# Prologue chunks in halves, the mix sum as one product, the mix result split earlier, the router on one copy of x

## The edit

- Chunks 3, 5 and 7 are loaded, rounded, subtracted and multiplied in halves, too (`HALVED`). On VectorE the cast of the edges moves behind chunk 1, the first mix scores behind chunk 3, and the count's other tiles (`cneg`, `pick`, `b1s`) behind chunk 8.
- The mix sums: VectorE multiplies the attention (a broadcast over 64 columns) into queries or keys (`mix_weigh`), and one product with the ones tile (`total`) sums over the nodes into all partitions. The table of the first sum's factors has 128 rows now (`wkb`). The mask and its making on GpSimd go; four of the prologue's constants instead of six are waited for. `keep_busy` calls with 25 products go, one with 4 comes.
- Head 0's exponential stands ahead of chunk 10's rounding on ScalarE.
- The mix result's transposes, copies and split stand ahead of the last head's diagonal on TensorE (`src_spread(7, 8)`), of its exponential on ScalarE, and of chunk 28's low part on VectorE; the residual's add of the queries goes into the last step of the loop.
- The router multiplies one fp32 copy of x (`xTf`, two copies by ScalarE) in place of both parts.

The diff, cut to its core:

```diff
@@ -59,6 +59,7 @@
...
+HALVED = (0, 1, 2, 3, 5, 7)
@@ -329,33 +331,34 @@
...
             load_halves(0)
+            load_halves(1)
...
-            load_halves(1)
+            load_halves(2)
+            sp.dma_start(pa[:, 0:D], wqb_d).then_inc(wq_in, 16)
+            load_halves(3)
...
             sp.dma_start(small[:], small_d).then_inc(small_in, 16)
-            sp.dma_start(pa[:, 0:D], wqb_d).then_inc(wq_in, 16)
-            sp.dma_start(wkm, wk_d).then_inc(wk_in, 16)
-            load_halves(2)
+            load_halves(5)
+            sp.dma_start(wkb, wk_d).then_inc(wk_in, 16)
...
-            for c in range(3, R):
-                load(c, c)
...
+                load_halves(c) if c in HALVED else load(c, c)
@@ -396,20 +399,15 @@
...
-            ch.link(nc.gpsimd.memset(hm, 0.0))
+            ch.link(nc.gpsimd.memset(mhalf, -0.5))
...
-            nc.gpsimd.affine_select(out=hm.rearrange("p (h c) -> p h c", c=64),
-                                    in_=hm.rearrange("p (h c) -> p h c", c=64),
-                                    compare_op=ALU.not_equal, fill=1.0, base=0,
-                                    pattern=[[-1, 12], [0, 64]], channel_multiplier=1).then_inc(consts, 1)
...
-            pool.wait_ge(consts, 6)
+            pool.wait_ge(consts, 4)
@@ -498,39 +496,47 @@
...
-                act.wait_ge(landed[c] if half else first_in[c], 16)
-                copy(whi[:, c, halves2[half]], raw[:, c, halves2[half]], hi_ready if half else first_hi)
+                if half:
+                    act.wait_ge(landed[c % R], landed_at(c))
+                else:
+                    act.wait_ge(first_in[c], 16)
+                    wait(act, used, c - S + 1)
+                copy(whi[:, c % S, halves2[half]], raw[:, c % R, halves2[half]], hi_ready if half else first_hi)
...
-            for c in (1, 2):
-                hi_half(c, 0)
-                hi_half(c, 1)
+            hi_halves(1)
+            hi_halves(2)
             qkv_copy(0, 0)
-            his(3)
+            hi_halves(3)
             qkv_copy(1, 1)
             his(4)
             qkv_copy(2, 2)
+            hi_halves(5)
             mix_softmax(2)
-            his(5)
             qkv_copy(3, 3)
+            his(6)
...
-            his(6)
             qkv_copy(4, 7)
-            his(7)
+            hi_halves(7)
...
             h_copy(0, 0, 1, used, 7)
             hT_copy(0)
             mix_softmax(6)
             his(9)
+            act.wait_ge(mix_pe, 5)
+            copy(mixa, ps[:, 5, 256:268], mix_act)
             h_copy(1, 1, 0, used, 8)
-            act.wait_ge(mix_pe, 6)
-            copy(mixa, ps[:, 5, 256:268], mix_act)
+            soft_exp(1)
             his(10)
-            soft_exp(1)
             h_copy(1, 1, 1, used, 9)
             AT_copy(1)
@@ -560,13 +566,13 @@
...
+            act.wait_ge(mix_pe, 7)
+            copy(xTh[:].rearrange("p b n -> p (b n)")[:, 0:512], ps[:, 7, :], mix_act)
+            copy(xTh[:].rearrange("p b n -> p (b n)")[:, 512:768], ps[:, 1, 0:256], mix_act)
             soft_exp(8)
             AT_copy(8)
...
-            act.wait_ge(mix_pe, 9)
-            copy(xTh[:].rearrange("p b n -> p (b n)")[:, 0:512], ps[:, 7, :], mix_act)
-            copy(xTh[:].rearrange("p b n -> p (b n)")[:, 512:768], ps[:, 4, 256:512], mix_act)
             o_hi(8, 1, o6_used)
@@ -579,6 +585,9 @@
...
             xT_hi(2)
+            for half in range(2):
+                act.wait_ge(xTl_ready, 3 + half)
+                copy(xTf[:, half * HALF:(half + 1) * HALF], ps[:, 2 + half, 0:HALF], xf0_ready)
             his(34)
@@ -774,74 +783,82 @@
...
-            dve.wait_ge(edges_in, 32)
-            dve.wait_ge(consts, 6)
-            link(V.tensor_copy(edg, edg.bitcast(I32)))
...
-                dve.wait_ge(hi_ready if half else first_hi, c + 1)
+                dve.wait_ge(hi_ready if half else first_hi, c + 1 if half else HALVED.index(c) + 1)
...
             lo_half(0, 0)
             xT_lo(1)
             lo_half(0, 1)
+            lo_halves(1)
+            dve.wait_ge(edges_in, 32)
+            dve.wait_ge(consts, 4)
+            link(V.tensor_copy(edg, edg.bitcast(I32)))
             for i in range(2):
                 V.tensor_tensor(soh[i], *onehot_of(8 * i), ALU.is_equal).then_inc(onehots, 1)
-            lo_half(1, 0)
-            lo_half(1, 1)
+            lo_halves(2)
             for i in range(2):
                 V.tensor_tensor(doh[i], *onehot_of(16 + 8 * i), ALU.is_equal).then_inc(onehots, 1)
-            lo_half(2, 0)
-            lo_half(2, 1)
+            lo_halves(3)
...
+            def mix_weigh(n_act, t):
+
+                dve.wait_ge(mix_act, n_act)
+                return V.tensor_tensor(by_head(xn[:]), by_head(t), mixa.unsqueeze(2).broadcast_to([P, 12, 64]), ALU.mult)
...
+            link(V.tensor_tensor(xn[:], qkv[:, 0:D], pa[:, 0:D], ALU.mult))
+            head_scores()
             dve.wait_ge(count_out, 1)
-            link(V.tensor_tensor(cnt[:], ps[:, 4, 0:P], ident[:], ALU.add))
+            V.tensor_tensor(cnt[:], ps[:, 4, 0:P], ident[:], ALU.add).then_inc(cnt_ready, 1)
+            dve.wait_ge(cnt_ready, 1)
+            los(4)
+            mix_max(1)
+            mix_norm(1)
+            lo_halves(5)
+            link(mix_weigh(2, qkv[:, 0:D]))
+            dve.wait_ge(wk_in, 16)
+            V.tensor_tensor(xn[:], xn[:], wkb, ALU.mult).then_inc(mix_dve, 1)
+            los(6)
+            lo_halves(7)
+            dve.wait_ge(qkv_copied, 4)
+            dve.wait_ge(mix_pe, 3)
+            link(V.tensor_tensor(halves(xn[:]), ps[:, 5:7, 0:HALF], halves(qkv[:, D:2 * D]), ALU.mult))
+            head_scores()
+            los(8)
...
-            dve.wait_ge(wk_in, 16)
-            link(V.tensor_tensor(wkm, wkm, hm, ALU.mult))
...
-            los(3)
-            mix_max(1)
-            mix_norm(1)
-            los(4)
-            los(5)
-            los(6)
-
-            dve.wait_ge(mix_pe, 3)
-            V.tensor_tensor(halves(gqm[0:12, :]), ps[0:12, 5:7, 0:HALF], halves(wkm), ALU.mult).then_inc(mix_dve, 1)
-            los(7)
-            dve.wait_ge(qkv_copied, 3)
-            dve.wait_ge(mix_pe, 4)
-            link(V.tensor_tensor(halves(xn[:]), ps[:, 5:7, 0:HALF], halves(qkv[:, D:2 * D]), ALU.mult))
-            head_scores()
-            los(8)
@@ -874,17 +891,15 @@
...
-            mix_max(5)
+            alpha_diag(0)
+            mix_max(4)
             mix_norm(3)
-            alpha_diag(0)
             los(9)
             scores(1, ps[:, 4, P:2 * P], zt1, al[:, 1:2])
+            mix_weigh(4, qkv[:, D:2 * D]).then_inc(mix_dve, 1)
             weights(1, zt1)
-
-            dve.wait_ge(mix_pe, 7)
-            V.tensor_tensor(halves(gqm[0:12, :]), ps[0:12, 5:7, 0:HALF], halves(hm), ALU.mult).then_inc(mix_dve, 1)
             los(10)
-            dve.wait_ge(mix_pe, 8)
+            dve.wait_ge(mix_pe, 6)
             dve.wait_ge(qkv_copied, 5)
             V.tensor_tensor(halves(qkv[:, 2 * D:3 * D]), ps[:, 5:7, 0:HALF], halves(qkv[:, 2 * D:3 * D]),
...
+                else:
+                    V.tensor_tensor(xres[:], xres[:], qkv[:, 0:D], ALU.add)
@@ -917,17 +934,16 @@
...
+            dve.wait_ge(mix_act, 6)
+            V.tensor_tensor(xTl[:].rearrange("p b n -> p (b n)")[:, 0:512], ps[:, 7, :],
+                            xTh[:].rearrange("p b n -> p (b n)")[:, 0:512].bitcast(F32), ALU.subtract)
+            V.tensor_tensor(xTl[:].rearrange("p b n -> p (b n)")[:, 512:768], ps[:, 1, 0:256],
+                            xTh[:].rearrange("p b n -> p (b n)")[:, 512:768].bitcast(F32), ALU.subtract).then_inc(mix_dve, 1)
             los(28)
             los(29)
             elu(8)
...
             o_lo(8)
             los(30)
-            V.tensor_tensor(xres[:], xres[:], qkv[:, 0:D], ALU.add)
@@ -1196,9 +1212,9 @@
...
-                    if c < 3 and t == 0:
-                        pe.wait_ge(first_lo, c + 1)
-                    elif t == 0 or c < 3 and t == 3:
+                    if c in HALVED and t == 0:
+                        pe.wait_ge(first_lo, HALVED.index(c) + 1)
+                    elif t == 0 or c in HALVED and t == 3:
                         ready(c)
@@ -1240,19 +1256,11 @@
...
-            def weigh(v, t):
-
-                pe.wait_ge(mix_act, v)
-                for half in range(2):
-                    ins = mm(ps[0:12, 5 + half, 0:HALF], mixa, t[:, half * HALF:(half + 1) * HALF], start=True, stop=True)
-                ins.then_inc(mix_pe, 1)
-
-            def spread(v):
+            def total(v):
 
                 pe.wait_ge(mix_dve, v)
                 for half in range(2):
-                    ins = mm(ps[:, 5 + half, 0:HALF], ones[0:12, :], gqm[0:12, half * HALF:(half + 1) * HALF],
-                             start=True, stop=True)
+                    ins = mm(ps[:, 5 + half, 0:HALF], ones[:], xn[:, half * HALF:(half + 1) * HALF], start=True, stop=True)
                 ins.then_inc(mix_pe, 1)
@@ -1302,42 +1310,38 @@
...
```

(41 more changed lines are left out.)

48 lines of the change are left out of this document (23 added, 25 removed).

## The computation

```python
xn = _layernorm(x, axis=-1)
x = x + _L0_gnn_ref(xn, edge_index, ...) + _L0_mix_ref(xn[None], ...)[0]
x = x + _L0_ffn_ref(_layernorm(x, axis=-1)[None], ...)[0]
```

## The kernel as it stood

| what | value |
|---|---|
| time, median of 3 runs | 673.83 us (673.37 to 674.31) |
| profiled execution | 673.28 us, its span 671.3 us |
| busy share of the span | TensorE 96%, VectorE 79%, ScalarE 63%, GpSimd 1% |
| DMA traffic | 196.15 MB, mean 292 GB/s |
| granted clock, mean; 70 to 105 us; 216 to 230 us | 0.989; 1.00; 0.88 |

### Profiler output for the unedited kernel

The page is one execution under the profiler, slowest core; times in us unless marked ns, Lnnn a source line. Parts: engine busy times, 40 slices in busy tenths (PEclk is TensorE's granted clock), DMA queues, the critical chain, the costliest instruction groups (busy, mean ns, idle before and its releaser), DMA issues.

```text
span 671.3 us, 9714 instructions
## 1 busy us (share of the span) xinstructions
PE 644.5 (96%) x3712; PEld 548.9 (82%) x3712; DVE 532.4 (79%) x489; ACT 420.9 (63%) x339; POOL 9.2 (1%) x19
## 2 busy tenths in 40 slices
PE   5799999999989999999999999999999999999897
PEld 4577899999986898888888888888888888896664
DVE  5977677777678798888888888888988986666764
ACT  4555777777654677776676777667667772361453
POOL 2000000000000000000000000000000000010000
PEclk8999999999989899999999999999999999999999
DMA  9996577685474699999999999999999996465000
GB/s 350 414 380 278 189 282 280 266 321 218 151 290 176 251 384 362 360 365 359 356 367 368 374 346 370 373 349 362 375 353 353 385 385 260 153 236 219 1 2 24
DMA packets 20215, 196.15 MB, mean 292 GB/s; under 512 B 2513, under 2 KB 2897, under 8 KB 5218
## 3 DMA queue, kind: packets, MB, share of 16 engines
q1 hardware_dynamic: 20194, 195.85, 75.8%
HBM read 195.45 MB, written 0.39 MB: 292 GB/s over the span
## 4 chain that ended last, share of the span: by engine, by line
PE 80%; DVE 9%; ACT 5%; issue 3%; DMA 2%; SPq 0%; POOL 0%; ACTq 0%
PE ps L1168 21%; PE ps L1169 20%; PE ps L1170 20%; ACT whi L434 3%; PE ps L1493 3%; DVE wlo L723 2%; PE ps L1428 2%; PE ps L1284 2%; DVE wlo L785 2%; PE ps L1600 1%; PE ps L1295 1%; PE ps L1617 1%; PE ps L1608 1%; DMA raw<-stream_d 1%; PE ps L1223 1%
## 5 line engine op out<-in xcount | busy, mean ns | idle before, releaser
L723 DVE TENSOR_TENSOR wlo<-raw,whi 128x3072 fp32r<-128x3072 f32 x110 | 362.5, 3297 | 59.5 <-ACT whi L434 58.8
L434 ACT ACTIVATE whi<-raw 128x3072 fp32r<-128x3072 f32 x110 | 299.8, 2726 | 62.2 <-PE ps L1170 60.5
L1168 PE MATMUL ps<-whi,xTh 128*128 128x512 f32 (+2 forms) x470 | 185.5, 395 | 8.7 <-DVE wlo L723 3.0
L1169 PE MATMUL ps<-wlo,xTh 128*128 128x512 f32 (+2 forms) x470 | 180.5, 384 | 0.0
L1170 PE MATMUL ps<-whi,xTl 128*128 128x512 f32 (+2 forms) x470 | 179.9, 383 | 0.0
L1168 PEld LDWEIGHTS ps<-whi,xTh 128*128 128x128 f32 x470 | 89.7, 191 | 27.2 <-DVE wlo L785 3.6
L1170 PEld LDWEIGHTS ps<-whi,xTl 128*128 128x128 f32 x470 | 90.0, 191 | 18.5
L1168 PE MATMUL ps<-whi,oTh 128*128 128x384 f32 x304 | 103.4, 340 | 0.5 <-DVE oTl L875 0.5
L1169 PEld LDWEIGHTS ps<-wlo,xTh 128*128 128x128 f32 x470 | 90.0, 191 | 15.4
L1169 PE MATMUL ps<-wlo,oTh 128*128 128x384 f32 x304 | 102.3, 336 | 0.0
L1170 PE MATMUL ps<-whi,oTl 128*128 128x384 f32 x304 | 102.1, 336 | 0.0
(11 more groups left out here) (273 smaller groups left out, 545.5 us busy)
## 6 DMA issues: line engine op xcount, KB each, us to landing
raw<-stream_d SPq DMA_DIRECT2D x114, 1536.0 KB, 8.2
raw<-stream_d SPq DMA_DIRECT2D x12, 768.0 KB, 8.7
raw<-stream_d SPq DMA_DIRECT2D x1, 1472.5 KB, 5.9
raw<-stream_d SPq DMA_DIRECT2D x1, 1280.0 KB, 7.6
qkv<-w_d SPq DMA_DIRECT2D x1, 1024.0 KB, 6.7
pa<-ga_d SPq DMA_DIRECT2D x1, 512.0 KB, 9.0
qkv<-wsm_d SPq DMA_DIRECT2D x1, 512.0 KB, 9.8
xres<-x_in_d SPq DMA_DIRECT2D x1, 384.0 KB, 3.0
```

Of the source, the lines that this page charges most:

```text
L434: nc.scalar.activation(whi[:, k % S, 0:n], raw[:, k % R, 0:n], ACT.Copy).then_inc(hi_ready, 1)
L723: V.tensor_tensor(wlo[:, k % S, 0:n], raw[:, k % R, 0:n], whi[:, k % S, 0:n].bitcast(F32), ALU.subtract).then_inc(lo_ready, 1)
L1168: mm(out, sh, wh, start=first, stop=False, skip_group_check=shared)
L1169: mm(out, sh, wl, start=False, stop=False, skip_group_check=shared)
```

## Measured

The edit saved 1.5% of the run time.

The changed kernel takes **663.71 us** (median of 4 runs, 662.85 to 664.53) where the kernel before takes 674.07 beside it (673.37 to 675.03): ratio 0.9845, 95% interval 0.9827 to 0.9864. That is 10.4 us less; the forecast was 665.7 us, its range 662.9 to 668.8. The profiled execution of the changed kernel took 664.53 us, its span is 662.6 us (671.3 before).

A forecast was written before the change was run, and what follows sets the result against it. TensorE was taken as the bound in expert layers and head loop, with gains where it waits or runs at half clock: prologue 4.4, last head 1.8, router 1.9, together 8.1 us, giving 665.7 us, range 662.9 to 668.8.

The forecast's parts named there:

- What bounds it: Expert layers and steady head loop: TensorE always busy, so an earlier start moves the end by as much.
- A, VectorE's part: Prologue: VectorE's waits fall from 8.4 to about 3.5 us; head 0's weights end at 57.5 instead of 62.99 us.
- 8.45 us: Prologue: time at which VectorE's first low part starts, when ScalarE's first half is done.
- A, TensorE's part: Prologue: TensorE stands still about 4.2 us, then half clock; aggregate at 61.9 us, 4.4 us earlier (3.4 to 5.6).
- Rival 1: Prologue: TensorE keeps full clock over the 4.2 us wait, gain 5.4 us, total 664.7 us; chance 0.15.
- B = 1.8: End of last head: early mix result removes the split's wait; 1.8 us gained, 0.8 with half clock, 2.0 at most.
- Rival 2: End of last head: half clock there too, gain only 0.8 us, total 666.7 us; chance 0.13.
- C = 1.9: Router: 12 products at 1.3 us, full clock behind them; chunk 35 starts 1.9 us earlier (1.3 to 2.9).
- Rival 3: Expert layers: transfers hide the earlier start; if the last chunk sets the end, 673.8 us; chance 0.06.
- Rival 4: Head loop: without fillers, half clock returns at each of six steps' waits, 1.6 us each; slower, 675.3 to 682; chance 0.05.
- The seven waits and 11 us: Whole kernel, mostly prologue: by the skill page's rule all seven waits found would be paid, some 11 us.
- The total: Whole kernel: 8.1 us off the profiled 673.28 gives 665.2; median 0.55 above, 665.7 us; forecast's chance 0.57.

The follow-up runs named there:

- the first profile: First profiled execution of the changed kernel, nothing further changed: 664.53 us, span 662.6 us; the median of its 4 runs is 663.71 us.
- the kernel with whole chunks: Chunks 3, 5 and 7 loaded, rounded, subtracted and multiplied whole again, against the changed kernel: 667.74 us, ratio 0.9917 to the kernel before.
- one rounding moved: ScalarE's rounding of chunk 9 put ahead of the second softmax's exponential, against the changed kernel: 661.72 us, ratio 0.9813 to the kernel before.
- the kernel before again: The kernel before, unchanged, profiled once more to see which half-clock stretches recur; no time is given, only its stretches.
- the changed kernel again: The changed kernel, nothing altered, profiled once more: 666.02 us (2 runs), ratio 0.9887 to the kernel before.

## Review

### Why the prediction was right, and where it was not

- **What bounds it:** right. Every part's gain was handed on by the loop and the expert layers; "to spread" and "to out" agree within 0.04 us in all kernels with the same code there, but for one half-clock stretch.
- **A, VectorE's part:** the mechanism was right. Of VectorE's nine waits (8.4 us) three remain (3.2 us; 3.5 forecast): the roundings of chunks 5 to 7, the mix sum, the alphas and the exponential end none now; the edge cast, whose wait stood ahead of these nine, has moved; the stretch is 48.66 us, 49.05 forecast. The term that missed is its start, "8.45 us": it was 7.77, because the first half landed at 6.25 us and not 6.94. The landing differs between executions. So the weights end at 56.43, not 57.5: 0.68 us from the start, 0.39 from the stretch.
- **A, TensorE's part:** standing still for 4.2 us, then half clock, was forecast, and the first profile shows 3.79 and half clock; 18.46 us to step 2, 18.3 forecast. What failed is taking that as fixed, and its size. Half clock against full was priced at 1.0 us; the table shows 16.4 at full clock and 17.6 to 18.5 with a half-clock stretch here, so 1.2 to 2.1, and both come with one and the same prologue. So A is not 4.4 (3.4 to 5.6) but 5.3 in the first profile, 6.0 in the second and up to 7.45 where the clock fell early (80.17 less 72.72). Rival 1, full clock, was given 0.15; its result came in two runs of this prologue, by another way than TensorE keeping its clock over the wait.
- **B = 1.8:** the steps came in order (0.50 and 1.55 us of wait where 1.0 and 1.8 stood, full clock), the size was 2.3, above the 2.0 given as the most: the two waits together are 0.75 us shorter than forecast. Rival 2, half clock there, came up once, in the kernel with whole chunks, behind the alphas, and cost 1.2 where 1.0 was priced.
- **C = 1.9:** 1.83, with the 1 us wait at chunk 35 (0.78) as forecast. The step that failed is that the clock's 1.6 us go because 12 products stand in place of 24: in two runs there was full clock behind 24. Only 0.64 us is the number's; the rest is a half-clock stretch whose cause is open, so the size came out in part by luck.
- **Rival 3** was small, but not nothing: no wait in the expert layers names a DMA, yet behind them "to projections" is 47.4 to 47.5 us in the kernel before and 47.9 to 49.0 in the versions with the new prologue. 0.5 to 1.5 us of the gain go there; in four of the profiles a half-clock stretch near the end takes 1.4 more (rows in the last section). A and B sized low and this left out cancel to a large part: 9.4 us by chunk 35, where 8.1 were forecast, 8.7 at the span's end.
- **Rival 4** did not come: the step's wait is 0.74 us with the clock up. The seven waits and 11 us in the paragraph behind the rivals do not follow from the prediction: it names four waits outside the head loop and one in each of the loop's six steps, and a rule for groups of products shorter than the waits between them does not fit steps of some 17 us with a wait of 1.14.
- **The total:** the forecast set the median 0.55 us above the profiled execution; it lies 0.82 below it (663.71 against 664.53), which is 1.4 of the 2.0 us between forecast and result. With the two later runs, the changed kernel's six lie between 662.85 and 666.13 us, on both sides of the forecast. That terms of the wrong size add up so closely is luck.

### What to carry to other kernels

Cut the span at a few rows and compare stretches, not totals: parts of 0.6 to 2.4 us showed to 0.04 us by stretch where the clock was the same, while whole runs differ by 2 us and more. Ask of each half-clock stretch whether it lies where TensorE has time to spare: there it is free, and can even save the stillness that would bring one later. A chain between VectorE and TensorE is shortened best by what lets the other begin sooner (halves: 3.1 us, some half of it perhaps by the clock; one rounding moved: 2.2 us, and in its profile 2.1 from the clock).

### What was not expected of the hardware

The same instructions behind the same waits keep the clock in one execution and lose it in the next. In ten profiles whose code up to head 0's alphas is the same but for the order of two small loads (the alphas are 12 products of 2 columns, at about 44.2 to 45.7 us), the clock fell at or just behind them in seven and not in three. Of TensorE's waits from 11 us on, those of 2.22 to 3.80 us were each followed by half clock. Shorter ones went either way: 1.50 at the transpose, 1.55 ahead of chunk 29 and 1.95 at the projections were not followed by it, and 1.95 at 11.45 us in the kernel before again was. Near the end the changed kernel, and then the changed kernel again, have:

```profile
621.25 3.58 PE L1239 MATMUL ps<-ones 128*128 128x256 bf16 x16
```

```profile
625.51 0.66 PE L1636 MATMUL ps<-ident,raw 128*128 128x128 f32 x4 [1.62 <-DVE raw L1156]
```

In five of the 14 profiles the clock falls behind a wait of 1.30 us, and 16 fillers take 3.4 to 3.6 us instead of 1.92; the wait of 1.62 us behind them goes, and the end comes no later (58.88 to 59.01 in the table). In four it falls behind that wait of 1.62 us, on products that the end hangs on (60.31 to 60.41). In five it falls at neither. The Trainium skill, page TensorE: Matmul & The Clock Gate, section What's actually happening, says that the chip's watch on activity runs freely and does not restart with the kernel, so that the point of change varies; it says so of the first products of a kernel. That one and the same code loses the clock in some profiles and not in others is in line with it, but does not show that this is the cause. The kernel before, with half clock behind its router in both of its profiles, neither supports nor excludes it.
